# Selecting the other core's rows on GpSimd and transposing them on TensorE in three of four row pairs of a two-layer attention kernel

## The chip, the cores and the metric

The kernel runs on all 8 cores of one Trainium2 chip, one program per core, with no communication between the cores. The metric is the device time in microseconds of the slowest core. Three runs of the kernel before gave 238.07, 237.89 and 238.64 us, median 238.07 us.

## The reference

The program computes two post-norm layers over x of shape (4, 1024, 128). "Cut" here means shortened to what is computed:

```
# layer 0, attention: 8 heads of 128, 2 latent kv groups of width 32, causal
q = x @ wq ; k = (x @ wk_down) @ wk_up ; v = (x @ wv_down) @ wv_up
x = layernorm(x + softmax(causal(q k^T * 128**-0.5)) v @ wo)
# layer 0, ffn: rows of x and columns of rhs rounded to int8 by their absolute maximum
x = layernorm(x + (q8(x) @ q8(rhs)) * scales)
# layer 1, attention: 16 heads of 8, rotary embedding on Q and K, causal
x = layernorm(x + softmax(causal(rope(Q) rope(K)^T / sqrt(8))) V @ W_O^T)
# layer 1, ffn: ternary weights
x = layernorm(x + gelu(x @ tern(W1)^T + b1) @ tern(W2)^T + b2)
```

## The kernel before, in words

**Split over the cores.** Two cores share one batch entry. Its 1024 rows are 8 tiles of 128, in 4 pairs of two tiles (`PAIRS`, index c or s). Both cores compute layer 0 for all 8 tiles, since layer 1 needs keys and values of all rows. In layer 1 each core takes one tile of each pair for itself ("own", tile 0 or 1 of the pair by the core's number) and needs the other only as keys and values. The program is the same on every core, so which tile is "own" comes in as data: `flag` has two columns, 1.0 in the column of the own tile and 0.0 in the other.

**Stages.** Attention work comes in groups (`GROUPS`): eight of layer 0 (pair c, kv group g), then four of layer 1 (pair s). Of each group there are three streams. "max" multiplies queries by keys into a bank `ps_s` on TensorE (L800) and takes the row maxima on VectorE (L1243 on the diagonal, L1246 elsewhere). "exp" multiplies keys by queries with the maximum folded in as extra rows, into `ps_st` (L816), and ScalarE takes the exponential into a ring of 10 `probs` buffers (L848); on the diagonal GpSimd cuts away the upper triangle (L957). "values" multiplies the probabilities into `ps_acc` (L764 and L761 in layer 0, L756 in layer 1).

Everything else is a "round": TensorE fills one of two `ps_pt` banks, and VectorE or ScalarE empties it. After both groups of a pair come the rounds and parts of `TAIL0`: A (transposes, L692), Y (output projection, L698), norm1, QX and FF (the int8 product, L702 and L707), norm2, which is VectorE writing the normalised rows of both tiles to `x2` (L1058), XT, KS, QS, V1 (L713, L717, L720, L723), and then own, rot, hi, lo, heads_hi and heads.

**The part that the change touches.** XT must give `xT1`: in its first 128 columns the transpose of the own tile, in the next 128 that of the other one. `ident_own[:, k, :]` is the identity times `flag[k]`. XT multiplies each tile of `x2` by one of the two masked identities and sums over both tiles, four products in all (L713), each of which the trace shows as two passes. ScalarE copies the bank to `xT1`. KS and QS make the rotary K and Q before the rotation is added up; V1 makes values. The part "own" on GpSimd multiplies both tiles by their flags (L988, twice) and adds them (L990) into `xo`, the own rows in row form, which are needed in Z, two stages later, as the residual. The part "rot" adds up the rotation (L997), "hi" (L911) and "lo" (L1204) split it into two rounded parts, and "heads_hi" and "heads" (L1007) spread the queries out for the heads. Then 24 DMAs (L628, L629, six for each of four units) bring keys and queries to `KF` and `queries`, where the max stream of layer 1 reads them.

**Parts of a norm.** VectorE makes the statistics (L1047, L1050), GpSimd adds epsilon and takes the power -1/2 (L981, L982), VectorE normalises (L1058). The ternary weights are made by GpSimd in ten long operations (L1016 to L1023). SyncE issues the DMAs in order.

**What sets the order.** Each engine runs a fixed list. `engine_orders()` makes it when the program is built: a list scheduler with a cost for each stage (`COST`, in ns), with `HANDOFF` ns from one engine to another, and with an urgency made of the length of what follows plus hand-set terms (`BONUS` by name, `EARLY` by name and index, `HOLDS` for the emptying of a bank). The list is then executed strictly in order on each engine, each item behind its semaphore waits. The costs are not times of the chip; where one is too low, an item stands earlier in its list than its inputs are ready, and what is behind it in the list waits too. `KEEP_WARM` names rounds ahead of which TensorE issues so many matmuls of 128x512 in bf16 into the bank that the round then overwrites (L780); their result is never read.

**Slots of the last feed-forward.** Pairs 0 to 2 are taken through H and gelu together (`MLP_SLOTS`), pair 3 by itself at the end. H is L739, emptied by ScalarE with Gelu (L897); O is L744, emptied by VectorE (L1156). Gelu and Exp live in different tables of ScalarE, loaded at L915 and L918 (the part "exp_back").

## Time and profile before

| what | value |
|---|---|
| median of the three runs | 238.07 us |
| profiled execution | 238.16 us |
| span of its slowest core (core 3) | 236.0 us |
| spans of all eight cores | 232.9 to 236.0 us |
| PE busy | 219.0 us, 93% |
| DVE busy | 170.0 us, 72% |
| ACT busy | 124.2 us, 53% |
| POOL busy | 76.9 us, 33% |

PE is TensorE's matmul side and PEld its weight loads, DVE is VectorE, ACT ScalarE, POOL GpSimd, SP SyncE. Busy time is the union of the instructions' spans; the ends of matmuls are modelled, so a PE row overlaps the next one, and the time from one start to the next tells more than the duration. "The chain" is the view that follows the last instruction back to what released it, step by step. PEclk is the TensorE clock granted, 1.00 being full.

### The profile page before, as it was taken

The page shows a single profiled execution, that of the slowest core. Times are in us where ns is not written, and L with a number is a line of the kernel's source. Part 1 is how long each engine was busy: PE and PEld are TensorE (multiplying, and loading weights), DVE is VectorE, ACT ScalarE, POOL GpSimd, SP SyncE. Part 2 cuts the span into 40 slices and gives each one's busy share as a digit, 9 for nine tenths or more (in the row PEclk, how much of TensorE's full clock was granted, in tenths as well). Part 3 has the DMA queues.
Part 4 walks back from the last instruction along what each step waited for, and adds up shares of the span by engine and source line. Part 5 has one row for each costly group of instructions (what it writes and reads, how often), then busy time and mean ns, then how long its engine had stood idle before and what let it go on. Part 6 is the DMA issues. An engine that isn't in the chain of part 4 may idle for free.

```text
span 236.0 us, 4846 instructions; the slowest of 8 cores (232.9 to 236.0 us)
## 1 busy us (share of the span) xinstructions
PE 219.0 (93%) x1557; PEld 128.1 (54%) x1557; DVE 170.0 (72%) x571; ACT 124.2 (53%) x242; POOL 76.9 (33%) x132
## 2 busy tenths in 40 slices
PE   7898799999999998899899999999899999999892
PEld 4465365655585343483374438567556666554641
DVE  0289998879789999789879849999529886310531
ACT  2233637555146454255545426765486867778720
POOL 8300202031515399925332323325631101130331
PEclk9999999999999999999999999999999999999998
DMA  6920039330000223000232123000023200000000
GB/s 127 315 48 3 0 86 290 96 81 4 1 3 0 60 78 78 1 3 1 67 78 65 40 64 83 22 0 3 3 75 78 55 2 3 3 3 0 21 16 11
DMA packets 9928, 11.59 MB, mean 49 GB/s; under 512 B 2466, under 2 KB 7458, under 8 KB 9762
## 3 DMA queue, kind: packets, MB, share of 16 engines
q1 hardware_dynamic: 9808, 11.06, 17.7%
q0 software_dynamic: 96, 0.23, 0.5%
q8 instruction: 13, 0.21, 0.4%
q14 instruction: 11, 0.09, 0.1%
HBM read 4.59 MB, written 0.26 MB: 21 GB/s over the span
## 4 chain that ended last, share of the span: by engine, by line
PE 67%; DVE 14%; issue 7%; POOL 7%; ACT 3%; POOLq 0%; DVEq 0%; ACTq 0%
PE ps_st L816 14%; PE ps_s L800 13%; PE ps_acc L756 9%; PE ps_acc L764 8%; DVE scratch L1243 4%; PE ps_pt L780 3%; PE ps_pt L687 2%; PE ps_pt L717 2%; PE ps_st L770 2%; PE ps_pt L661 1%; PE ps_pt L739 1%; POOL tern L1016 1%; POOL tern L1018 1%; PE ps_pt L650 1%; PE ps_pt L713 1%
## 5 line engine op out<-in xcount | busy, mean ns | idle before, releaser
L848 ACT ACTIVATE probs<-ps_st 128x512 f32<-128x512 f32 x152 | 85.2, 597 | 50.6 <-PE ps_st L816 50.0
L1243 DVE CUSTOM_DVE_ANT_0 scratch<-ps_s,causal 128x256 bf16<-128x256 f32 (+3 forms) x128 | 63.4, 517 | 7.6 <-PE ps_s L800 6.3
L957 POOL TENSOR_SCALAR_AFFINE_SELECT probs<-probs 128x512 f32<-128x512 f32 (+1 forms) x40 | 21.7, 544 | 102.2 <-ACT probs L848 101.5
L1246 DVE TENSOR_REDUCE mx<-ps_s 128x1 f32<-128x512 f32 x64 | 43.9, 686 | 9.3 <-PE ps_s L800 8.6
L800 PE MATMUL ps_s<-KT,queries 96*128 96x512 f32 (+2 forms) x96 | 33.5, 412 | 1.7 <-DVE mx L1243 1.1
L816 PE MATMUL ps_st<-queries,KF 102*128 102x512 f32 x80 | 33.2, 450 | 1.9 <-ACT probs L848 1.9
L764 PE MATMUL ps_acc<-probs,V 128*64 128x512 f32 x128 | 34.3, 616 | 0.5 <-DVE qr L1088 0.4
L800 PE MATMUL ps_s<-KF,queries 100*128 100x512 f32 (+1 forms) x96 | 31.2, 389 | 0.0
L816 PE MATMUL ps_st<-queries,KT 98*128 98x512 f32 x72 | 27.1, 415 | 0.7 <-DMA queries<-mrow 0.5
L800 PEld LDWEIGHTS ps_s<-KT,queries 96*128 96x128 f32 x96 | 16.9, 191 | 16.1 <-DVE mx L1246 6.3
L756 PE MATMUL ps_acc<-probs,V 128*9 128x128 f32 x640 | 24.8, 274 | 0.0
L800 PEld LDWEIGHTS ps_s<-KF,queries 100*128 100x128 f32 x96 | 16.6, 189 | 9.4 <-DVE mx L1243 4.0
L816 PEld LDWEIGHTS ps_st<-queries,KF 102*128 102x128 f32 x80 | 14.6, 190 | 10.0 <-ACT probs L848 6.5
L756 PEld LDWEIGHTS ps_acc<-probs,V 128*9 128x9 f32 x640 | 13.6, 90 | 10.8 <-issue 7.1
L816 PEld LDWEIGHTS ps_st<-queries,KT 98*128 98x128 f32 x72 | 12.9, 189 | 6.4 <-ACT probs L848 4.7
L855 ACT ACTIVATE OT<-ps_acc 128x512 f32<-128x512 f32 x12 | 7.1, 595 | 11.5 <-PE ps_acc L761 9.6
L981 POOL TENSOR_SCALAR var<-mv 128x2 f32<-128x2 f32 (+1 forms) x16 | 3.8, 238 | 25.7 <-DVE mv L1050 25.5
L764 PEld LDWEIGHTS ps_acc<-probs,V 128*64 128x64 f32 x128 | 6.5, 134 | 9.6 <-issue 8.4
L982 POOL TENSOR_TENSOR rstd<-var,minus_half 128x2 f32<-128x2 f32 (+1 forms) x16 | 10.2, 637 | 1.3
L1243 DVE DVE_READ_ACCUMULATOR2_ANT mx<- 128x1 f32 x128 | 10.6, 82 | 0.1
L661 PE MATMUL ps_pt<-xT,QHLm 128*96 128x256 f32 x32 | 10.0, 448 | 0.5 <-DVE queries L1084 0.3
L780 PE MATMUL ps_pt<-causal,ident_b 128*128 128x512 bf16 x37 | 10.2, 381 | 0.1
(149 smaller groups left out, 278.5 us busy)
## 6 DMA issues: line engine op xcount, KB each, us to landing
queries<-QHLm SPq DMA_DIRECT2D x48, 64.0 KB, 2.0
queries<-QHL SPq DMA_DIRECT2D x24, 64.0 KB, 2.1
KF<-QHL SPq DMA_DIRECT2D x48, 32.0 KB, 1.9
rope<-rope_in SPq DMA_DIRECT2D x1, 1024.0 KB, 10.2
packB<-packB_in SPq DMA_DIRECT2D x1, 965.0 KB, 7.4
xT<-xT_in SPq DMA_DIRECT2D x2, 256.0 KB, 6.4
xr<-xr_in SPq DMA_DIRECT2D x1, 512.0 KB, 12.7
packB<-packB_in SPq DMA_DIRECT2D x1, 512.0 KB, 6.3
```

The lines of the kernel that those rows point to most:

```text
L661: last = pe.matmul(pt[0:SPLIT_ROWS, col(k, PAIR)], wq3[:, g, 2 * jp + k, :], xT[:, PAIR * c:PAIR * c + PAIR], start=True, stop=True)
L756: last = pe.matmul(acc[BLOCK * j:BLOCK * j + HD1 + 1, P * u:P * u + P], V1[:, i, HU * u + j, :], pr[:, P * j:P * j + P], start=(u == 0 and ...
L764: last = pe.matmul(acc[64 * u:64 * u + 64, :], V0[:, i, g, :], pr, start=(i == 0), stop=False, skip_group_check=True, tile_position=(0, 64 ...
L780: pe.matmul(bank(*a)[:, :], ident_b[:, :], causal0[:, 0:256].bitcast(BF16), start=True, stop=True)
L800: pe.matmul(ps_s[m % S_RING][:, 0:wide], q, k, start=True, stop=True).then_inc(s_full, 1)
L816: pe.matmul(out[:, :], k, q, start=True, stop=True).then_inc(st_full, 1)
L848: act.activation(probs[:, e % PROBS_RING, :], ps_st[e % ST_RING][:, :], ACT.Exp, scale=SCALE[GROUPS[E_STEPS[e][0]][0]]).then_inc(st_free, 1)
L855: act.activation(OT[:, G % 2, :], ps_acc[G % ACC_RING][:, :], ACT.Copy).then_inc(acc_free, 1)
L957: return pool.affine_select(out=view, in_=view, compare_op=ALU.is_ge, fill=0.0, base=0, pattern=[[0, heads], [1, P]], channel_multiplier=-1)
L982: pool.tensor_tensor(rstd[:, k, 0:tiles], var[:, k, 0:tiles], minus_half[:, 0:tiles], ALU.pow).then_inc(rstd_ready, 1)
L1243: dve.tensor_tensor_reduce(out=scratch[:, m % 2, 0:w], in0=src, in1=(causal0, causal1)[l][:, 512 - w:512], scale=1.0, scalar=LOWEST, op0=A ...
L1246: dve.reduce_max(dst, src, axis=AX.X).then_inc(s_free, 1)
```

## The change

For pairs 0 to 2 (`BY_POOL = 3`) the part "own" is put ahead of XT, GpSimd also selects the other core's rows (two multiplications by the flags the other way round, and an addition, into `xh`), and XT becomes two transposes by the plain identity, of `xo` and of `xh`. Pair 3 stays as it is. The buffer `others` is used by one pair after the other, so from pair 1 on GpSimd waits for the XT of the pair before ahead of writing it. In the same step the constants of the scheduler and of `KEEP_WARM` are changed.

```diff
+BY_POOL = 3
-HANDOFF = 200
+HANDOFF = 170
 KEEP_WARM = {
-    "F 11": 3, "Z 3": 1, "XT3 3": 10, "H (3, 0)": 1, "O 3": 2, "A1 1": 4, "XT3 0": 2, "Y 0": 4, "A1 3": 1, "H (3, 1)": 1, "XT3 1": 2,
-    "X 4": 5, "FF 0": 1,
+    "F 11": 3, "Z 3": 1, "XT3 3": 10, "H (3, 0)": 1, "A1 1": 4, "XT3 0": 2, "A1 3": 1, "H (3, 1)": 1, "X 4": 5, "X 5": 1, "XT3 1": 1,
+    "QX 3": 2, "Z 0": 2, "F 8": 2, "Y 0": 1, "Z 1": 1,
 }
 COST = {
...
-    "RSB": (('pe', 220), ('dve', 200)), "SUM": (('pe', 110), ('dve', 340)), "X": (('pe', 88), ('act', 160)), "F": (('pe', 430), ('dve', 650)),
+    "RSB": (('pe', 220), ('dve', 200)), "SUM": (('pe', 99), ('dve', 340)), "X": (('pe', 70), ('act', 160)), "F": (('pe', 430), ('dve', 650)),
...
-    "own": (('pool', 1000),), "rot": (('pool', 855),), "hi": (('act', 370),), "lo": (('dve', 645),), "heads": (('pool', 1000),),
-    "heads_hi": (('pool', 1250),), "gelu": (('act', 1350),), "exp_back": (('act', 2025),), "split": (('dve', 480),),
+    "own": (('pool', 1000),), "rot": (('pool', 855),), "hi": (('act', 370),), "lo": (('dve', 645),), "heads": (('pool', 1250),),
+    "heads_hi": (('pool', 1250),), "gelu": (('act', 1350),), "exp_back": (('act', 3037),), "split": (('dve', 480),),
@@ stages
+    if step[1] == "own" and step[2] < BY_POOL:
+        return (("pool", 2100),)
+    if step[1] == "XT" and step[2] < BY_POOL:
+        return (("pe", 220), ("act", 270))
@@ needs_of
-        "XT": lambda: [p("norm2", arg), p("rhs")],
+        "XT": lambda: [p("own", arg)] if arg < BY_POOL else [p("norm2", arg), p("rhs")],
@@ engine_orders
-    chains += [[(kind, name, c) for kind, name in TAIL0] for c in range(PAIRS)]
+    chains += [[(kind, name, c) for kind, name in TAIL0] for c in range(BY_POOL, PAIRS)]
+    for c in range(BY_POOL):
+        tail = [(kind, name, c) for kind, name in TAIL0 if name != "own"]
+        at = tail.index(("round", "XT", c))
+        chains += [tail[:at] + [("part", "own", c)] + tail[at:]]
 BONUS = {
...
-    "KS": 20000, "A": 60000, "FF": 5000, "norm2": -5000, "Y": 9000, "V": 5000, "norm4": 200000, "norm3": 0, "lo": 200000, "heads": -10000,
-    "SUM": -5000, "gelu": 10000, "QX": 60000, "A1": -20000, "XT3": 20000, "own": -10000, "rot": 60000, "take": 20000, "Q": -8000,
-    "hi": -60000, "O": 17000,
+    "KS": 20000, "A": 60000, "FF": 5000, "norm2": -5000, "Y": 9000, "V": 6000, "norm4": 200000, "norm3": 0, "lo": 200000, "heads": -10000,
+    "SUM": -5000, "gelu": 2000, "QX": 60000, "A1": -20000, "XT3": 12000, "own": -10000, "rot": 60000, "take": 20000, "Q": -8000, "hi": 60000,
+    "O": 17000, "heads_hi": -20000, "rhs": -8000,
 }
 EARLY = {
-    "gelu 0": 20000, "norm4 1": -1000, "exp 10": -300, "out 1": -300, "gelu 3": 3000, "WQ 0": -1000, "norm4 3": 60000, "SUM 0": -60000,
-    "values 10": -1000, "max 9": 3000, "KS 1": -1000, "A1 2": 20000,
+    "gelu 0": 20000, "norm4 1": -1000, "exp 10": -300, "out 1": -300, "gelu 3": 3000, "WQ 0": 2000, "norm4 3": 60000, "SUM 0": -60000,
+    "values 10": -1000, "max 9": 3000, "KS 1": -1000, "A1 2": 20000, "ternary (1, 0)": -1000, "Z 3": 300, "QD (1, 1, 1)": -300, "max 6": 300,
+    "QS (3, 3)": 300, "Y 3": 8000, "QX 1": 300, "split 5": -60000,
 }
-HOLDS = 200000
+HOLDS = 60000
+        others = sb("others", [P, 2, D])
+        xh = sb("xh", [P, D])
@@ TensorE
+                elif name == "XT" and arg < BY_POOL:
+                    pe.wait_ge(xo_done, arg + 1)
+                    pe.transpose(pt[:, col(0)], xo[:, arg, :], ident[:, :])
+                    last = pe.transpose(pt[:, col(1)], xh[:, :], ident[:, :])
                 elif name == "XT":
                     pe.wait_ge(x2_done, arg + 1)
                     pe.wait_ge(own_done, 1)
@@ GpSimd, part "own"
                     for t in range(2):
                         last = pool.tensor_scalar(halves[:, t, :], x2[:, s % 2, t, :], parts["flag"][:, t:t + 1], None, ALU.mult)
                     then(last)
+                    if s < BY_POOL:
+                        if s:
+                            pool.wait_ge(*full("XT", s - 1))
+                        for t in range(2):
+                            last = pool.tensor_scalar(others[:, t, :], x2[:, s % 2, t, :], parts["flag"][:, 1 - t:2 - t], None, ALU.mult)
+                        then(last)
+                        then(pool.tensor_tensor(xh[:, :], others[:, 0, :], others[:, 1, :], ALU.add))
                     then(pool.tensor_tensor(xo[:, s, :], halves[:, 0, :], halves[:, 1, :], ALU.add))
                     pool.sem_inc(xo_done, 1)
```

## Rows read from the trace of the kernel before

**Rows 1.** Busy time by stretch: window, then each engine (x instructions), clock, DMA.

```profile
60.00:80.00 20.00, 19.96 (x103) 11.68 (x101) 17.27 (x59) 8.61 (x18) 8.17 (x14) 1.00 0.05 10
80.00:100.00 20.00, 17.69 (x82) 8.90 (x83) 17.98 (x50) 8.77 (x17) 16.89 (x18) 1.00 0.21 55
140.00:160.00 20.00, 19.91 (x211) 13.10 (x211) 18.62 (x65) 12.57 (x24) 5.83 (x11) 1.00 0.13 33
```

**Rows 2.** The chain that ended last, pieces: start us, us, what.

```profile
47.20 0.88 PE ps_pt L780 x4
63.98 0.89 PE ps_pt L713 x8
97.33 0.65 POOL probs L957
119.09 1.01 PE ps_pt L713 x8
217.42 1.28 ACT L918
219.96 0.89 PE ps_pt L744 x8
230.28 0.60 PE ps_pt L780 x2
230.89 0.91 PE ps_pt L744 x8
```

**Rows 3.** Timeline at XT of pair 0: start us, us, engine, line, operation.

```profile
62.23 1.20 POOL L988 TENSOR_SCALAR halves<-x,packB 128x128 f32<-128x128 f32 x2 [0.82 <-DVE x L1058]
63.52 0.46 POOL L990 TENSOR_TENSOR xo<-halves 128x128 f32<-128x128 f32 x1
63.82 1.05 PE L713 MATMUL ps_pt<-ident_own,x 128*128 128x128 f32 x8
64.71 0.60 PE L687 MATMUL ps_pt<-ident,OT 128*128 128x128 f32 x4
65.06 0.60 PE L800 MATMUL ps_s<-KT,queries 96*128 96x256 f32 x2
```

**Rows 4.** Timeline at the norms and XT of pairs 0 and 1.

```profile
52.94 0.59 DVE L1058 TENSOR_SCALAR x<-r,mv,rstd 128x128 f32<-128x128 f32 x2
94.44 1.28 POOL L1019 TENSOR_TENSOR tern<-tern 128x512 f32<-128x512 f32 x1
94.72 1.56 DVE L1058 TENSOR_SCALAR x<-r,mv,rstd 128x128 f32<-128x128 f32 x2
96.38 1.13 PE L713 MATMUL ps_pt<-ident_own,x 128*128 128x128 f32 x8 [0.84 <-issue]
99.22 1.20 POOL L988 TENSOR_SCALAR halves<-x,packB 128x128 f32<-128x128 f32 x2 [0.21 <-POOL packB L1023]
```

**Rows 5.** Timeline of ScalarE and TensorE at the end.

```profile
219.46 0.50 PE L816 MATMUL ps_st<-queries,KF 102*128 102x512 f32 x1 [1.49 <-ACT probs L848]
228.91 1.75 ACT L897 ACTIVATE QHL<-ps_pt,packB 128x128 f32<-128x128 f32 x4 [0.64 <-PE ps_pt L739]
```

**Rows 6.** Timeline: keys and queries of pairs 1 and 2 to layer 1.

```profile
111.67 0.57 SPq L628 DMA_DIRECT2D KF<-QHL  x1
123.25 0.49 PE L800 MATMUL ps_s<-KF,queries 100*128 100x512 f32 x1
129.57 2.16 POOL L1007 TENSOR_TENSOR QHLm<-QHL,packB 128x512 fp32r<-128x512 f32 x2 [4.30 <-DMA queries<-QHLm]
131.81 0.53 SPq L628 DMA_DIRECT2D KF<-QHL  x1
132.38 0.58 SPq L629 DMA_DIRECT2D queries<-QHLm  x1
139.09 0.86 PE L800 MATMUL ps_s<-KF,queries 100*128 100x512 f32 x3
```

**Rows 7.** The page's DMA issues: count, KB each, us to landing.

```profile
queries<-QHLm SPq DMA_DIRECT2D x48, 64.0 KB, 2.0
```

## The prediction

> **What bounds the kernel now.** I read the busy time by stretch first, then the chain of waits, then the timeline at each place that the diff touches. The stretches show TensorE busy for 19.96 of 20 us at 60 to 80 and for 19.91 at 140 to 160, with VectorE close behind (17.27 and 18.62), and a dip of TensorE to 17.69 at 80 to 100, where GpSimd is at 16.89 [rows 1]. So TensorE is the bound in the places of the first and third XT, VectorE is a near second, and in the 20 us around the second XT GpSimd is one too. The chain agrees: it runs through XT of pairs 0 and 2 (0.89 and 1.01 us), but at pair 1 it is on GpSimd until 97.33 + 0.65 [rows 2]. The profiled execution took 238.16 us, its slowest core 236.0, so 2.2 us lie around the span; it is 0.09 above the median of 238.07, which I use as the base.
>
> **XT on TensorE.** Removed are four products, eight passes, per pair. From the start of L713 to that of what follows it 0.89 us pass at pair 0 (63.82 to 64.71). Added are two transposes of the same size by the plain identity. Four such transposes (L687) take 0.35 us from start to start (64.71 to 65.06) [rows 3], two 0.18; elsewhere the pitch is nearer 0.11 each, so I take 0.24. Saved: 0.65 us a pair, 1.95 us in three. Two of the three lie on the chain [rows 2]: 1.3 us. The one of pair 1 does not; it is worth 0 to 0.65, and I take 0.2, since it is GpSimd that ends the wait there. Together -1.5, with bounds of 0 (VectorE, at 93% of its stretch, takes all of it back) and -1.95.
>
> **The two fillers ahead of O of pair 3.** They go. Before, they start at 230.28, and the eight passes of O come at 230.89 [rows 2]. O needs the four gelu outputs of ScalarE, four in 1.75 us from 228.91, so the last comes at 230.66 [rows 5], and the third one some 0.44 earlier, at 230.22. Without the fillers, O's first six passes (0.11 us each, from 0.91 over eight [rows 2]) run from about 230.3 to 231.0, and the last two end at 231.2 or 231.3, against 231.8 before. Nothing after that covers it: VectorE, GpSimd and the output DMA follow in a row. I take -0.4, bounds -0.2 and -0.6.
>
> **Other fillers.** Outside O, five go (three at Y 0, one at XT3 1, one at FF 0) and eight come (two each at QX 3, Z 0 and F 8, one each at X 5 and Z 1). One costs 0.22 us (0.88 for four at 47.20, on the chain) [rows 2]. That is -1.1 and +1.76, net +0.66; some of the new ones fill a wait, some make one. I take +0.5, bounds -0.7 and +1.8.
>
> **The return from Gelu to Exp.** The scheduler's cost of exp_back rises by half. Before, ScalarE loads the Exp table at 217.42 for 1.28 us, and TensorE stands 1.49 us before the next keys-by-queries product at 219.46; only behind that comes O of the next pair, 0.89 us, which needs nothing of the table [rows 2, 5]. With a table that the scheduler thinks is later, O is likely to be put into the gap. Worth 0.89 if it does, 0 if the list keeps its order; I take -0.6.
>
> **Longer "own" on GpSimd.** Before, it takes 1.29 us from the start of the first multiplication to that of the addition and 0.46 for the addition, 1.75 us [rows 3], and XT does not wait for it. After, it is two of each, 2 x 1.29 + 2 x 0.46 plus a semaphore, 3.5 us, and XT waits. The chain KS, QS, rot, lo, heads, DMAs therefore starts 3.5 us later behind x2, in each of three pairs. That is hidden if TensorE's list puts other work there. But the scheduler counts 2.1 us for it, so XT may stand up to 1.4 us too early, and TensorE's exp, max and values queued behind it wait too, and with them ScalarE and VectorE. Bounds 0 and 3 x 1.4 = 4.2. I take +0.3, near the lower one: the cost of "own" was 0.75 us too low before, at no price that the chain shows, and two stretches out of three have GpSimd at 8.17 and 5.83 of 20 us [rows 1]. The wait for the XT of the pair before costs nothing: the second and third XT start at 96.38 and 119.09 [rows 2, 4], so 22 us apart, the first two further. At pair 3 nothing changes here.
>
> **GpSimd against VectorE.** Two normalisations on VectorE take 0.59 us at 52.94, and 1.56 at 94.72, where a two-input operation of GpSimd runs from 94.44 for 1.28; the first of them ends only after it [rows 4]. The change adds 5.2 us of GpSimd work (three times 1.75), six multiplications and three additions. Most of VectorE's operations there read a PSUM bank and show no such stretching. If one in each pair is caught for half an operation of 0.6 us it is 0.9 us of VectorE, mostly with TensorE as the bound: I take +0.1, bounds 0 and 1.0. The Trainium skill ("GPSIMD Engine Reference", section "1. Specifications") says that GpSimd's SBUF interface is shared with VectorE and contends with its two-port modes and two-input operations, which speaks against this change; the trace agrees, with 1.56 us against 0.59. Were every pair to pay the full 0.97 of that row, it would be +2.9 instead of +0.1.
>
> **The new order.** HANDOFF, HOLDS, and the terms of hi, gelu and heads_hi reorder all lists. No row prices that. A better order can win back part of the 17 us in which TensorE is idle (236.0 less 219.0 busy), a worse one adds to them; the nearest sizes are the 2.3 us that TensorE is idle at 80 to 100 [rows 1] and the 1.49 at the table load [rows 5], so I take 0 with bounds of -1.7 and +1.7.
>
> **Sum.** -1.5 - 0.4 + 0.5 - 0.6 + 0.3 + 0.1 = -1.6 us: 238.07 - 1.6 = 236.5 us. By itself, this case lies between 235.6 and 237.3.
>
> **Rivals.**
>
> *GpSimd's queue at pair 1 (slower).* x2 of pair 1 is ready at 96.28 and XT starts at 96.38, but GpSimd starts "own" only at 99.22, since ternary operations and masks are ahead of it [rows 4]. If that stays, XT follows at 99.22 + 3.5 = 102.7, 6.3 us later. The first key DMA of pair 1 moves from 111.67 to 118.0; a unit is six DMAs of 0.62 us, landing 2.0 us after the last [rows 6, 7], so it is there at 123.7, against a first use at 123.25 [rows 6]: 0.4 late. GpSimd's L1007 of pair 2, which already waits 4.30 us for pair 1's DMAs, moves to 135.9, and pair 2's first unit lands at 138.1 + 3.1 + 0.6 + 2.0 = 143.8, against a use at about 139.6 [rows 6]: TensorE stands 4.2 us. VectorE has slack later on to win back some 1 us of that. So 236.5 - 0.3 + 3.2 = 239.4 us. It decides from a stand of 1.9 us on. For it: the bonus of own stays at -10000. Against: XT now hangs on own, so its urgency rises with what follows, and the lists can change places.
>
> *The freed time is hidden.* VectorE, at 86 to 93% in those stretches [rows 1], ends the next wait, and fillers and the new order cancel the rest; only O stays: 238.07 - 0.4 + 0.3 = 238.0 us.
>
> *The order gives more.* All of XT (-1.95), the table gap (-0.9) and 1 us of the idle time at 80 to 100 by a better placing of the ternary work: 238.07 - 1.95 - 0.4 - 0.9 + 0.5 - 1.0 + 0.4 = 234.7 us.
>
> *The clock.* If TensorE's clock fell from 2.4 to 1.2 GHz for transposes in place of products, and stayed there for the work behind it, of the size of two of the old XT (2 x 0.89 us [rows 2]) in each pair, that would double: 236.5 + 3 x 1.8 = 241.9 us. Against it: the clock is 1.00 in all stretches shown, with 48 transposes of L687 among them [rows 1, 3]. The Trainium skill ("TensorE: Matmul & The Clock Gate", section "Part 4: PE-mode transpose") says that transposes do not count as activity that brings the full clock; the trace has too few in a row to contradict it, and in three pairs only six transposes come in.
>
> **Chances.** The forecast (faster by 0.7 to 2.4 us) 0.51, the better order 0.15, hidden 0.17, GpSimd's queue 0.15, the clock 0.02. A measurement of this kernel tells about 0.3%, 0.7 us, from no change. Faster 0.51 + 0.15 = 0.66, same 0.17, slower 0.17. The range runs from 234.6, under the better order, to 239.4, the slower rival: outside lie the clock, and some 0.15 of the tails of both.
>
> **What would show it.** Right: L713 with 8 passes instead of 32; two transposes with a pitch of some 0.11 us in three places and no wait of TensorE over 0.5 us ahead of them; L744 of pair 3 right behind the last gelu; no wait of over a microsecond behind the second table load; GpSimd at about 82 us. Wrong: TensorE or its weight loads waiting for GpSimd's L990 or for the DMAs of L628 and L629, a later first key DMA of pair 1 with a max stream that stands, or a chain that has as much of TensorE in it as before at the same time.

## The result: 241.06 us, slower by 1.2%

The changed kernel takes 241.06 us (median of 4 runs, 240.03 to 241.61), the kernel before 237.98 beside it: a ratio of 1.0124 with a 95% interval of 1.008 to 1.0167. The prediction of 236.5 us, faster, is wrong, and the time lies outside its range (234.6 to 239.4).

The profiled execution took 240.03 us. Its cores, each with span and mean granted clock of TensorE:

```profile
core 0: 238.3 us, clock 0.985
...
core 3: 238.0 us, clock 0.995
...
core 7: 234.5 us, clock 0.996
```

The mean clock is below 1 on every core. On cores 3, 4 and 7 the loss lies behind 230 us only, where TensorE has little or nothing left to do (core 7 has a clock of 1.00 up to 230 us). Stretches of core 0, to be held against [rows 1] (window, then PE, PEld, DVE, ACT, POOL with instructions, clock, DMA share, GB/s):

```profile
60.00:80.00 20.00, 19.70 (x99) 10.85 (x97) 17.30 (x57) 10.54 (x21) 7.26 (x14) 1.00 0.02 5
80.00:100.00 20.00, 19.57 (x99) 11.44 (x99) 18.73 (x57) 10.25 (x21) 8.69 (x14) 1.00 0.13 32
120.00:140.00 20.00, 18.27 (x68) 8.22 (x67) 10.66 (x33) 7.89 (x16) 15.59 (x17) 0.83 0.22 55
140.00:160.00 20.00, 18.61 (x190) 12.48 (x189) 18.09 (x64) 10.36 (x22) 8.84 (x15) 1.00 0.25 61
```

The row of the kernel before (core 3) for the third of them:

```profile
120.00:140.00 20.00, 19.73 (x88) 9.73 (x89) 15.24 (x53) 9.05 (x18) 5.17 (x8) 1.00 0.25 64
```

The dip of TensorE at 80 to 100 is gone (17.69 before, 19.57 now), and another one stands at 120 to 140: TensorE is busy for 18.27 us in place of 19.73, and part of that at half its clock (0.83 in the mean); VectorE works 10.66 of 20 us in place of 15.24, GpSimd 15.59 in place of 5.17. The timeline of core 0 there (start us, us, engine, line, operation, [idle before <- releaser]):

```profile
112.47 1.20 POOL L1004 TENSOR_SCALAR halves<-x,packB 128x128 f32<-128x128 f32 x2 [0.52 <-DVE x L1081]
113.76 1.18 POOL L1010 TENSOR_SCALAR others<-x,packB 128x128 f32<-128x128 f32 x2
116.36 1.04 POOL L1030 TENSOR_TENSOR QHLm<-QHL,packB 128x512 fp32r<-128x512 f32 x1 [0.35 <-POOL xo L1013]
117.48 0.53 SPq L640 DMA_DIRECT2D KF<-QHL  x1
117.61 1.57 POOL L1039 TENSOR_SCALAR tern<-packB,wsc 128x512 f32<-128x512 f32 x1 [0.21 <-POOL QHLm L1030]
123.46 1.00 POOL L1020 TENSOR_TENSOR krot<-packA 128x384 f32<-128x384 f32 x1
123.99 0.94 PE L816 MATMUL ps_s<-KF,queries 100*128 100x512 f32 x3 [1.11 <-issue]
124.49 0.52 ACT L927 ACTIVATE QHL<-krot 128x384 fp32r<-128x384 f32 x1 [2.63 <-POOL krot L1020]
125.55 0.80 PE L832 MATMUL ps_st<-queries,KT 98*128 98x512 f32 x1 [0.62 <-ACT probs L864]
126.28 1.97 PE L780 MATMUL ps_acc<-probs,V 128*64 128x512 f32 x4
129.76 1.98 PE L780 MATMUL ps_acc<-probs,V 128*64 128x512 f32 x4
132.76 1.08 PE L780 MATMUL ps_acc<-probs,V 128*64 128x512 f32 x4
```

Read it from the top. The first key DMA of pair 1 goes out at 117.48 (111.67 before [rows 6], on a core that got to its first max product 2.1 us later; counted from there it is 106.3 against 98.4). Two things hold it back. GpSimd makes the longer own of pair 2 ahead of the heads of pair 1, which end at 117.40. The other is seen in what SyncE waited for at 110 to 120 us (waits: us in total, times, longest):

```profile
SPq L627 <- ACT mrow L852: 7.7, 1, 7.7
SPq L640 <- POOLq L1032: 0.7, 1, 0.7
```

L627 sends a row of maxima for the queries of layer 0 (`queries<-mrow`), in pairs of DMAs, and SyncE issues its DMAs strictly in order. Before, the keys of pair 1 stand behind the 8th such pair, issued at 110.34 on core 3; now they stand behind the 9th, for which SyncE waits 7.7 us, until 115.33. Only then does it wait for the heads, for 0.7 us. So the heads alone hold the keys for 0.7 us. Then four ternary operations stand ahead of rot of pair 2 (krot, 123.46), and ScalarE waits 2.63 us for it with its next exp queued behind. TensorE waits 1.11 us ahead of its first product with the new keys; the trace names no releaser for it, and the last DMA of the unit was issued at 121.78, 2.2 us before. After that stand four values products take 1.97 us twice, in place of 1.08: the clock is at half (1.2 of 2.4 GHz; 0.53 in the window 125 to 130), and back to full by 132.76. The chain that ended last runs through GpSimd from 116.36 to 124.47.

**How the time comes together.** It is the slowest of eight cores, plus some 2 us (1.7 in this execution, 2.2 in that of before). I split each core's span at two VectorE instructions: A, from the start to the first max; B, from there to the last normalisation; C, from there to the end. All from the timelines of the eight cores; the medians are over cores, "least" is the fastest core.

| kernel | A, least to most | B least | B median | C |
|---|---|---|---|---|
| before | 9.8 to 13.2 | 220.5 | 221.0 | 2.3 |
| changed | 10.1 to 12.3 | 221.5 | 222.8 | 2.8 to 3.2 |
| new constants, old code (e2) | 10.3 to 13.1 | 220.2 | 220.2 | 2.3 |
| new lists, old code (e4) | 9.5 to 11.9 | 221.0 | 222.4 | 2.3 |
| transposes only (e5, again f5) | 10.0 to 13.8 | 219.9 | 220.2, 221.5 | 2.3 |
| same, filled at XT 1 (f6) | 10.0 to 12.0 | 219.9 | 220.1 | 2.3 |

A belongs to no kernel: the first max starts 9.5 to 11.2 or 11.7 to 13.8 us after the start of a core, whatever the kernel. The least B repeats: 219.9 in both e5 and f5, 221.5 and 221.6 in the changed kernel and in f1, which adds eight tiny writes. A core that loses the clock within B is 1 to 3 us behind. Other cores aren't all as fast as the fastest, either: in the kernel before, those without such a loss lie at 220.5 to 221.3. Two losses of the change are seen at once: B (1.0 us on the fastest core, 1.8 on the median one) and C (0.5 to 0.9).

The median B of the new lists has a source that is not the clock. From the first max to the 9th exp it is 32.7 us on all eight cores of before, 32.3 on the fastest ones of e4 and of the changed kernel, but 33.0 and 33.2 on two cores of the changed kernel and 33.0 to 33.9 on five of e4. Here are core 0 and then core 3 of the changed kernel, both at full clock:

```profile
40.00:45.00 5.00, 4.98 (x31) 3.37 (x28) 4.93 (x21) 3.53 (x8) 0.00 (x0) 1.00 0.32 80
40.00:45.00 5.00, 4.36 (x25) 2.69 (x25) 4.16 (x17) 1.61 (x4) 0.00 (x0) 1.00 0.45 108
```

On core 3 TensorE stands 0.83 us ahead of a max product of layer 0 at 40.64. What it waits for the trace doesn't name, and no run tried it.

### The profile page after: what moved, and what is told of

Same layout as the page of the kernel before. It is cut to its first block, busy times and chain, and to the rows that moved or that the text cites. A ratio compares the mean times of both kernels' runs of the same rounds, so it can differ in the third digit from the quotient of the medians.

```text
span 238.3 us, 4819 instructions; the slowest of 8 cores (234.5 to 238.3 us)
## 1 busy us (share of the span) xinstructions
PE 219.7 (92%) x1540; PEld 124.7 (52%) x1540; DVE 166.5 (70%) x571; ACT 123.5 (52%) x242; POOL 81.8 (34%) x141
## 4 chain that ended last, share of the span: by engine, by line
PE 62%; DVE 15%; issue 8%; POOL 7%; ACT 4%; DMA 2%; POOLq 0%; SPq 0%; DVEq 0%; ACTq 0%
PE ps_s L816 14%; PE ps_st L832 14%; PE ps_acc L780 9%; PE ps_acc L772 8%; DVE scratch L1266 4%; DMA xT<-xT_in 2%; ACT probs L864 2%; DVE x L1081 1%; PE ps_pt L699 1%; PE ps_pt L796 1%; PE ps_pt L755 1%; PE ps_pt L662 1%; PE ps_pt L733 1%; PE ps_pt L710 1%; PE ps_acc L777 1%
## 5 line engine op out<-in xcount | busy, mean ns | idle before, releaser
L864 ACT ACTIVATE probs<-ps_st 128x512 f32<-128x512 f32 x152 | 84.1, 595 | 51.0 <-PE ps_st L832 50.6
L1266 DVE CUSTOM_DVE_ANT_0 scratch<-ps_s,causal 128x256 bf16<-128x256 f32 (+3 forms) x128 | 63.2, 517 | 13.2 <-PE ps_s L816 12.4
L973 POOL TENSOR_SCALAR_AFFINE_SELECT probs<-probs 128x512 f32<-128x512 f32 (+1 forms) x40 | 22.0, 552 | 95.0 <-ACT probs L864 94.1
L780 PE MATMUL ps_acc<-probs,V 128*64 128x512 f32 x128 | 36.3, 647 | 0.0
L816 PE MATMUL ps_s<-KF,queries 100*128 100x512 f32 (+1 forms) x96 | 33.9, 402 | 2.5 <-issue 1.1
L816 PE MATMUL ps_s<-KT,queries 96*128 96x512 f32 (+2 forms) x96 | 32.9, 407 | 1.2 <-DVE mx L1266 0.6
L832 PE MATMUL ps_st<-queries,KF 102*128 102x512 f32 x80 | 33.2, 444 | 0.8 <-ACT probs L864 0.8
L832 PE MATMUL ps_st<-queries,KT 98*128 98x512 f32 x72 | 26.5, 422 | 1.2 <-ACT probs L864 0.6
L816 PEld LDWEIGHTS ps_s<-KT,queries 96*128 96x128 f32 x96 | 16.7, 190 | 15.6 <-DVE mx L1266 7.6
L832 PEld LDWEIGHTS ps_st<-queries,KT 98*128 98x128 f32 x72 | 13.1, 197 | 5.5 <-ACT probs L864 3.7
L871 ACT ACTIVATE OT<-ps_acc 128x512 f32<-128x512 f32 x12 | 7.2, 597 | 16.8 <-PE ps_acc L777 13.1
L796 PE MATMUL ps_pt<-causal,ident_b 128*128 128x512 bf16 x38 | 10.9, 382 | 0.3 <-ACT xT L852 0.3
L998 POOL TENSOR_TENSOR rstd<-var,minus_half 128x2 f32<-128x2 f32 (+1 forms) x16 | 10.3, 642 | 1.3
L1179 DVE TENSOR_TENSOR tern<-ps_pt,tern 128x128 f32<-128x128 f32 x4 | 1.2, 290 | 11.8 <-PE ps_pt L760 11.8
```

Of the source, the lines that this page charges most:

```text
L780: last = pe.matmul(acc[64 * u:64 * u + 64, :], V0[:, i, g, :], pr, start=(i == 0), stop=False, skip_group_check=True, tile_position=(0, 64 ...
L796: pe.matmul(bank(*a)[:, :], ident_b[:, :], causal0[:, 0:256].bitcast(BF16), start=True, stop=True)
L816: pe.matmul(ps_s[m % S_RING][:, 0:wide], q, k, start=True, stop=True).then_inc(s_full, 1)
L832: pe.matmul(out[:, :], k, q, start=True, stop=True).then_inc(st_full, 1)
L864: act.activation(probs[:, e % PROBS_RING, :], ps_st[e % ST_RING][:, :], ACT.Exp, scale=SCALE[GROUPS[E_STEPS[e][0]][0]]).then_inc(st_free, 1)
L871: act.activation(OT[:, G % 2, :], ps_acc[G % ACC_RING][:, :], ACT.Copy).then_inc(acc_free, 1)
```

## The experiments

Ratios are to the kernel before on the same chip, with 95% intervals.

**Code and order apart.** e1 has the new code and the old constants (its scheduler re-orders); e2 the new constants and `BY_POOL = 0`; e3 the new code with every engine's list as before; e4 the old XT and own with exactly the changed kernel's lists.

```diff
 e1, e3: HANDOFF, KEEP_WARM, COST, BONUS, EARLY, HOLDS of the kernel before
 e2: -BY_POOL = 3
     +BY_POOL = 0
 e3: +PLAN_POOL = 0   # the scheduler's part uses this one
 e4: +PLAN_POOL = 3
     -BY_POOL = 3
     +BY_POOL = 0     # the kernel's part
```

> The changed kernel with every constant of the scheduler and of KEEP_WARM as before; only BY_POOL = 3, with its costs for own and XT and its place of own ahead of XT, stays. The scheduler makes a new order from that. Theory A (the new constants are what costs: they put XT of pair 0 at 75 us instead of 64 and pair 0's key DMAs at 90 instead of 77, from which the late keys of pair 1 and the stand of VectorE at 114 to 125 follow): 236 to 238 us. Theory B (the longer own on GpSimd ahead of heads of the pair before, and ahead of XT, costs under any constants): 240 us or more. If both weigh, 238.5 to 240.

> The changed kernel with BY_POOL = 0, so XT is four products everywhere and own stands behind V1 in the chain as before, with all the new constants. Theory A (constants): 240 us or more, with key DMAs of pair 1 late. Theory B (own on GpSimd): 237 to 238.5 us, as before. The scheduler is chaotic, so a third theory C is that any re-ordering moves the time by 1 to 2 us either way: then this run can lie anywhere in 236 to 241, and only the two runs with a fixed order tell.

> Each engine's list exactly as before (old constants, order made as if BY_POOL were 0), but own selects both tiles and XT is two transposes in pairs 0 to 2. XT of pair 1 then stands at its old place in TensorE's list, where x2 was ready at 96.3 us, while own ends at 99.2 + 3.5 = 102.7. Theory A (order costs, the code gains): XT 0 waits 2 us, XT 1 waits 6 us, XT 2 waits 3.5 us on TensorE in line, less 3 x 0.65, so 243 to 247 us. If the waits are absorbed by the slack of the streams, 237 to 240.

> Each engine's list exactly as in the changed kernel (own ahead of XT, new constants), but XT is the four masked products and own selects only its own tile, 1.75 us instead of 3.5. Theory A (the order costs, not the length of own): 240.5 to 242 us, that is the changed kernel's time plus up to 2 us of TensorE. Theory B (the length of own costs): 238 to 239.5 us, since heads of pair 1 then run 1.75 us earlier and the stand before the keys of pair 1 shrinks from about 11 us by that much, and TensorE's clock stays at its upper level.

Measured: e1 256.03 us, 1.0757 [1.070, 1.0814]; e2 238.28, 0.9993 [0.9968, 1.0019]; e3 252.34, 1.0593 [1.0564, 1.0622]; e4 239.81, 1.0065 [1.0037, 1.0093]. What TensorE waited for at XT in e3, core 0 (waits: us in total, times, longest):

```profile
PE ps_pt L722 <- POOLq L1014: 13.0, 3, 7.4
```

So XT behind own, in the old list, costs 14 us, most of it in three waits; all eight cores have a mean clock of only 0.951 to 0.971 there, so a part of it is clock. That is more than I expected (243 to 247 us). The constants alone do nothing, but with the new code they matter: with the old ones the scheduler's order (e1) is worse than the old lists. The changed kernel is at 1.0124 because the new order takes back nearly all of those 14 us; that order costs 0.65% (1.5 us) with the old code, between the two ranges that I had expected for e4, and the new code on it costs the rest, 0.6% (1.4 us).

**The two halves of the code apart, in the order before.** e5: XT of pairs 0 to 2 as two transposes of the x2 tiles by the plain identity, nothing selected (own and other rows change places on every second core). e6: own also makes `xh`, which nobody reads.

```diff
 e5, f5:
+                    if arg < 3:
+                        for t in range(2):
+                            last = pe.transpose(pt[:, col(t)], x2[:, arg % 2, t, :], ident[:, :])
+                    else:
 e6 (GpSimd, own, pairs 0 to 2):
+                            last = pool.tensor_scalar(others[:, t, :], x2[:, s % 2, t, :], parts["flag"][:, 1 - t:2 - t], None, ALU.mult)
+                        then(last)
+                        then(pool.tensor_tensor(xh[:, :], others[:, 0, :], others[:, 1, :], ALU.add))
```

> The kernel before with its own order; XT of pairs 0 to 2 is two transposes of the two tiles of x2 as they stand, and no engine selects: the part left out is the choice of the own tile, so on every second core own and other are exchanged in xT1. It measures the term 'XT on TensorE' by itself. The prediction said -1.5 us with bounds of 0 and -1.95. If TensorE's time counts: 236.2 to 237.0 us. If VectorE or a later wait takes it back: 237.7 to 238.5.

> The kernel before with its own order and XT, but own of pairs 0 to 2 also makes the other tile (two multiplications, one addition, 1.75 us more on GpSimd each), which nobody reads. It tells the cost of GpSimd's time alone, without XT waiting for it. If only the wait of XT costs: 237.8 to 238.6 us. If the port or GpSimd's queue costs by itself: up to 240.

Measured: e5 239.59 us, 1.0048 [1.0018, 1.0078]; e6 238.66, 1.0006 [0.9986, 1.0026]. GpSimd's work by itself costs nothing that the time can tell; B is that of before (220.5 and 221.0), and C is 2.6 on all cores in place of 2.3. The transposes by themselves, with no wait added, made the kernel slower, above both ranges that I had expected. I had no explanation then; it came from the next three.

**Why shorter XT is slower.** e9 makes each transpose of e5 four times, so that TensorE is as long in them as before. e10 keeps two transposes and puts three filler products (0.66 us) ahead. f5 is e5 again, f6 has the fillers at XT 1 only.

```diff
 e9:
+                            for _ in range(4):
+                                last = pe.transpose(...)
 e10 (f6: 3 if arg == 1 else 0):
+                        for _ in range(3):
+                            pe.matmul(pt[:, :], ident_b[:, :], causal0[:, 0:256].bitcast(BF16), start=True, stop=True)
```

> The kernel before, all lists as before, the three XT as transposes by the plain identity as in the run with transposes only, but each transpose made four times: TensorE spends as long in them as in the eight masked passes (8 x 0.11 us). The run with two transposes took 1.0048 of before. If it is the shorter TensorE time that disturbs what follows (transfers and VectorE's operations falling elsewhere), this one is back at 0.999 to 1.001 of before. If transposes as such cost (a clock that does not see them as work, now 24 in place of 6), it is at 1.005 or above, and more cores show a clock below 1.00 than the 26% of before.

> The same two transposes, with three filler products (0.22 us each) ahead of them in TensorE's list, so that TensorE is busy as long as with the masked products, and with products instead of transposes. If the loss of the run with transposes only comes from the shorter time or from thinner activity, this is 0.999 to 1.001 of before, and the share of cores below full clock is back from 45% to some 26%. If it comes from the own and the other half having changed places on every second core, or from the transposes as such, it stays near 1.005.

> The run with two unselected transposes in place of the eight passes, once more. It had 1.0048 [1.0018, 1.0078] with 45% of the cores below full clock; a profile showed the full-clock cores 0.6 us faster than before and one core 3 us slower. If that is a property of the kernel it is 1.003 to 1.006 again; if it was chance in which cores lost the clock, it is 0.997 to 1.001.

> The two unselected transposes in all three places, with three filler products (0.66 us) put back at XT of pair 1 only. If the half clock behind XT 1 is the whole loss of the run with transposes alone (1.004 to 1.005), it is gone, and what is left are some 0.5 us of XT 0 and the little of XT 2: 0.997 to 0.999 of before, with the share of cores below full clock back at some 25%. If the loss is spread over other places, it is 1.002 to 1.004.

Measured: e9 238.32 us, 1.0004 [0.9987, 1.0021]; e10 238.22, 1.0001 [0.9978, 1.0024]; f5 239.88, 1.004 [1.0006, 1.0074]; f6 237.61, 0.9977 [0.9952, 1.0002]. The place is behind XT of pair 1. Here are two cores of f5, in its profiled execution, core 1 ahead of core 6. First TensorE's timeline of core 1 and its stretches (columns as above):

```profile
94.69 0.41 PE L713 MATMUL ps_pt<-ident,x 128*128 128x128 f32 x2 [0.85 <-issue]
96.42 1.33 PE L768 MATMUL ps_acc<-probs,V 128*64 128x512 f32 x4 [0.51 <-POOL probs L961]
98.54 2.08 PE L721 MATMUL ps_pt<-packA,packB 128*128 128x256 f32 x4
```

```profile
92.00:96.00 4.00, 2.92 (x11) 1.05 (x10) 4.00 (x11) 0.86 (x2) 3.77 (x5) 1.00 0.07 18
96.00:100.00 4.00, 3.58 (x12) 1.90 (x13) 0.87 (x3) 1.19 (x2) 2.98 (x5) 0.64 0.00 0
```

Then the same of core 6, which is 2.0 us ahead, so its stretches are taken 2 us earlier:

```profile
92.66 0.41 PE L713 MATMUL ps_pt<-ident,x 128*128 128x128 f32 x2 [0.86 <-issue]
94.40 1.08 PE L768 MATMUL ps_acc<-probs,V 128*64 128x512 f32 x4 [0.51 <-POOL probs L961]
95.84 1.13 PE L721 MATMUL ps_pt<-packA,packB 128*128 128x256 f32 x4
```

```profile
90.00:94.00 4.00, 2.89 (x11) 0.99 (x9) 4.00 (x9) 0.82 (x3) 3.77 (x5) 1.00 0.08 18
94.00:98.00 4.00, 3.60 (x20) 2.47 (x21) 1.69 (x5) 1.18 (x2) 2.97 (x5) 1.00 0.00 0
```

The same instructions with the same idle times (0.85 and 0.51 us, with only short work between) run on both. In the first stretch both do the same (TensorE 2.92 and 2.89 of 4 us). On core 1 the clock then falls to half: L721 takes 2.08 us against 1.13. From the start of the 37th exp of ScalarE to that of the 49th, which spans this place, it is 20.9 us on four cores of f5 and on one of e5, and 19.3 or 19.4 on every other core of both and on all eight of before, e9, e10 and f6. So each fall costs 1.6 us, and with eight cores the slowest is likely to have one. The others gain: B is 219.9 on the fastest, against 220.5 before, 0.6 us. f6 keeps that gain (B median 220.1) and loses the fall; its time, 0.9977, is just not clear of 1. That the fall costs this much is shown; why some cores fall and others don't, at the same activity, stays open.

e9 also bears on the rival of the clock. It has 24 transposes where before had products, for the same time on TensorE, and it costs nothing, with 29% of its core spans below a clock of 0.995, against 23% of the kernel before beside it and 45% in e5. (That share is a weak measure: e2 has 49% and loses nothing, since a fall ahead of the first max or at the very end counts as well.) The Trainium skill ("TensorE: Matmul & The Clock Gate", section "Part 4: PE-mode transpose") says that a transpose does not count as TensorE being busy in the same way, so that full clock does not set in for it; groups of eight of them, among products, do not show that here.

**The dip at 120 to 140.** e7 puts heads of pair 1 ahead of own of pair 2 in GpSimd's list of the changed kernel; e11 does that and puts rot 2 ahead of the third ternary step; e8 puts six fillers ahead of the max product that waits for the keys; f3 lets the scheduler place XT 0 early, with own at its true cost.

```diff
 e7, e11:  +ahead("pool", ("part", "heads", 1), ("part", "own", 2))
 e11:      +ahead("pool", ("part", "rot", 2), ("part", "ternary", (0, 2)))
 e8:       +if (G, u, j, k0) == (NG0 + 1, 0, 0, 0):
           +    for _ in range(6):
           +        pe.matmul(ps_s[m % S_RING][:, :], ident_b[:, :], causal0[:, 0:256].bitcast(BF16), start=True, stop=True)
 f3:       -        return (("pool", 2100),)
           +        return (("pool", 3500),)
           +EARLY = {"XT 0": 20000, ...
```

> The changed kernel with one item moved in GpSimd's list: heads of pair 1 ahead of own of pair 2. If the stand before pair 1's keys comes from the 3.5 us of own ahead of heads, the first key DMA of pair 1 moves from 117.5 to about 114, the gap of VectorE shrinks by 2 to 3 us, XT of pair 2 starts 1.1 us later, and the time is 239 to 240 us. If the gap is set by rot and the ternary operations instead, TensorE still stands at 125 and the time stays at 240.5 to 241.5.

> The changed kernel with six fillers of 128x512 in bf16 ahead of the first max product of pair 1, behind its buffer wait and ahead of its wait for keys. They cost TensorE 1.3 us, of which 1.1 is a gap. If the loss is mostly the drop of the clock to about 0.5 that follows the gap on three cores of the profile, the clock stays at 1.00 there and the slowest core gains 2 to 3 us: 238 to 239. If the loss is the late keys themselves, 240.5 to 241.5.

> The changed kernel with two steps of GpSimd's list moved: heads of pair 1 ahead of own of pair 2 (alone this gave 0.3% back), and rot of pair 2 ahead of the last of the three ternary steps that stand ahead of it. If ScalarE's stand at hi of pair 2 (2.6 us, it waits for rot 2 while exp 67 stands behind it) and with it the half clock behind 124 us carry the rest of the loss, the stand shrinks by 1 to 2 us and the kernel comes to 237.5 to 239, 0.998 to 1.003 of before. If the rest lies in the order as a whole, it stays at 240, 1.008.

> The changed kernel, re-ordered by its own scheduler with XT of pair 0 made urgent and own counted at 3500 in place of 2100: the scheduler puts XT of pair 0 some 9 us earlier. If the late keys of pair 1 are what holds the changed kernel, its first max product of pair 1 comes 2 us or more earlier than 114.7 us after the first max, and the time falls to 238 to 240. If every order that the scheduler finds around the longer own is worse, as its own count says (218.1 against 215.5), the time is 242 to 244.

Measured: e7 240.17 us, 1.0092 [1.0058, 1.0127]; e8 242.21, 1.0151 [1.0095, 1.0208]; e11 240.9, 1.0139 [1.0093, 1.0184]; f3 244.93, 1.0268 [1.0223, 1.0313]. e8 and f3 lie above everything that I had expected for them.

To see where time is won and lost I read, from each core's timeline, the start of the n-th exp of ScalarE after the first max (fastest core, us; row 64 is the 64th after the first exp, which is the 65th):

| exp after the first | before | e4 | changed | e7 | e11 | f3 |
|---|---|---|---|---|---|---|
| 24th | 58.1 | 53.3 | 53.3 | 53.2 | 53.3 | 53.2 |
| 64th | 115.1 | 108.5 | 106.7 | 107.6 | 107.7 | 107.1 |
| 72nd | 129.2 | 122.9 | 123.4 | 122.9 | 123.5 | 118.5 |
| 96th | 157.2 | 161.1 | 161.4 | 161.0 | 161.7 | 161.8 |
| last | 206.8 | 208.5 | 209.0 | 208.5 | 209.2 | 211.5 |

Between e4 and the changed kernel only the code differs. By the 64th exp the new code is 1.8 us ahead: nearly the 1.95 that three XT can give. By the 72nd it is 0.5 behind. So the time was freed, and spent again in the dip.

The time from the 65th exp to the 73rd shows what is in it: 14.1 us on all cores of before, 14.4 or 14.5 on all of e4, 16.7 on five cores of the changed kernel and 18.9 on the three whose clock falls at 125 us. So 2.2 us are waits, on every core, and another 2.2 the half clock, on some.

e7 has 15.3 on all eight, and no fall. It is 0.9 us ahead of e4 by the 64th exp and level with it at the 72nd and at the last one: the freed time is hidden there, no more. But its keys don't come earlier, though I had expected some 3.5 us. Counted from the first max and on the fastest core, the first key DMA of pair 1 goes out at 106.5 us, against 106.2 in the changed kernel, though the heads are ready 4.7 us ahead of it. What SyncE waited for in e7, core 3, at 110 to 120 us:

```profile
SPq L637 <- ACT mrow L862: 8.7, 1, 8.7
```

So in e7 it is the place of the keys behind the rows of maxima in SyncE's list that sets their start; no run moved them in that list alone.

e8 has 16.7 on all eight: the fillers do prevent the fall here, but four of its cores fall later, from the 97th to the 105th exp (6.9 to 8.7 us in place of 5.7 or 5.8), a place where three cores of e4 fall as well, and none of before (6.1 or 6.2 on all).

In e11 ScalarE's wait for krot is 0.39 us in place of 2.63, and the time does not follow; that theory of mine (the wait at hi 2 as the rest of the loss) fell. Four of its cores, among them the three slowest, lose 1.5 us between the 57th and the 65th exp, ahead of the dip, to a fall of the clock (0.79 on core 7 from 112 to 120 us, 1.00 on core 0).

f3 brings the keys of pair 1 out 5.5 us earlier (100.7 in place of 106.2 on the fastest core) and is 4.9 us ahead at the 72nd exp, and all of it is gone by the 96th. Behind that it loses 2 us more against the changed kernel, and there the clock is down on all eight cores (0.61 to 0.82 from 168 to 178 us). So earlier keys alone don't save the time; but f3 is a new order everywhere, so it doesn't tell what they are worth in the changed kernel's. What remains is the order as a whole: the last exp comes 1.7 us later than before even on the fastest core of e4, and of this B keeps 0.5 us. Which of its many moves costs that was not tried one by one; on the median core e4 loses 1.4 us of B, the rest of it in the place at 40 us and in falls of the clock from 171 us on (cores 0, 3 and 6).

**The end.** In the changed kernel the last output DMA lands late. The DMA view of core 0's last 4 us, of the changed kernel and then of f1 (queue: packets, MB, share; then the issue: count, KB, us to landing):

```profile
q1 hardware_dynamic: 144, 0.07, 4.0%
q14 instruction: 1, 0.01, 0.3%
out<-x SPq DMA_DIRECT2D x1, 64.0 KB, 2.4
```

```profile
q1 hardware_dynamic: 144, 0.07, 3.4%
out<-x SPq DMA_DIRECT2D x1, 64.0 KB, 1.5
```

A block of instructions is fetched (8192 bytes) 1.3 us after the last output DMA is issued, on one of the 16 DMA engines that carry it; 15 parts are there after 1.53 us, the one of that engine after 2.45. GpSimd's program has grown by some ten instructions, and the kernel before has no such fetch near its end; in e3, which has the same growth in the old list, it comes 6.4 us ahead of that DMA, and C is 2.3. To test it, f1 gives GpSimd of the changed kernel eight tiny writes more, f2 that of the kernel before ten, where it idles anyway; f4 is e7 with the eight.

```diff
+                    if e == 118:
+                        for n in range(8):          # f2: 10
+                            pool.memset(spare[:, n:n + 1], 0.0)
                     pool.wait_ge(st_free, e + 1)
```

> The changed kernel with eight tiny writes (128x1) more on GpSimd at a place where it idles for 3.8 us. If the 8 KB instruction transfer beside the last output DMA is what makes its landing take 2.4 us in place of 1.5, it now comes earlier: landing 1.5 us on every core, and the time falls by 0.8 us, from 241.0 to 240.2. If the transfer has nothing to do with it, the landing stays at 2.4 and the time at 241.

> The kernel before with ten such tiny writes on GpSimd, hidden in an idle stretch. If the instruction transfer is the cause, it now falls beside the last output DMA: landing about 2.4 us in place of 1.5, and 238.9 in place of 238.1, 1.003. If ten instructions don't bring it there (one more or less moves it by more than a microsecond), the landing stays 1.5 and the time 1.000.

> The changed kernel with heads of pair 1 ahead of own of pair 2 and the eight tiny writes of GpSimd. The first alone had 1.0092 of before; the second makes the last landing 1.5 us in place of 2.4 and should give 0.7 us of that back: 1.006. If the cores that lose the clock set the time whatever the end does, it stays at 1.009.

Measured: f1 241.55 us, 1.0129 [1.0086, 1.0172]; f2 239.09, 1.0022 [1.0, 1.0045]; f4 240.0, 1.0077 [1.0048, 1.0107]. In the profiles it is plain: C is 2.3 us on all cores of f1 and f4 (one at 2.4), and 2.8 to 3.2 on all of f2. In the time it is at the edge of what can be told: f2 has the sign and about the size; f4 is 0.15% under e7; f1 shows nothing of the 0.8 us that I expected; its slowest core in the profile (core 1, clock 0.982) is one that lost the clock. The Trainium skill ("Runtime: NRT & Kernel Launch", section "Instruction fetch mechanics") says that the cost of crossing from one block of 16 KiB of instructions to the next is mostly hidden. The fetch here is one packet of 8192 bytes, and it isn't hidden where the last output waits beside it (landing after 2.45 us in place of 1.53).

**The fillers ahead of O of pair 3.** e12 is the kernel before without them.

```diff
-"O 3": 2,
```

> The kernel before without the two filler products ahead of O of pair 3, no list changed. My prediction had this at -0.4 us (bounds -0.2 and -0.6): 237.6 against 238.0, 0.998. If the fillers only filled a wait for ScalarE's last gelu, or held the clock up for the end, it is 1.000 to 1.002.

Measured: 238.21 us, 0.9996 [0.9978, 1.0014]. In the profile, B is 220.1 on the fastest core against 220.5: 0.3 us, too small for the time to tell.

## Why the prediction was wrong

The step that failed first is the largest term, XT on TensorE at -1.5 us: the time was freed and did not reach the end. The second is that XT's new wait and the lists that make room for it stood in the sum at +0.3 and 0, and they cost 1.5 us (e4). Of the measured 1.24%, those 1.5 us are 0.65, and the rest, 1.4 us, is the new code on the new lists: 0.5 to 0.9 us of it at the end (C), and some 0.5 in B. Term by term:

- **XT on TensorE, -1.5 us: wrong in what becomes of it.** The duration was right within 0.1 us. Here are the transposes of pair 0 in the changed kernel:

```profile
65.48 0.46 POOL L1013 TENSOR_TENSOR xo<-halves 128x128 f32<-128x128 f32 x1
75.31 0.30 PE L722 MATMUL ps_pt<-ident,xo 128*128 128x128 f32 x1
75.45 0.27 PE L723 MATMUL ps_pt<-ident,xh 128*128 128x128 f32 x1
```

  The pitch is 0.14 us (0.11 elsewhere), and what follows starts at 75.65, 0.34 us behind the first (0.24 taken). But the sum counted 0.65 us for every pair that bounds. In the order before, it is 0.6 us in all, on cores at full clock, and above nothing in the time: +1.1 and +0.9 us (e5, f5), since the freed time opens a hole behind XT 1 in which cores lose the clock. In the new order it is 1.8 us by the 64th exp, and nothing by the 72nd. The bound that I gave for the case that VectorE takes all of it back, 0, was not high enough.
- **The new order, 0 (bounds -1.7 and +1.7): missed by 1.5 us.** e4 measured 239.81 against 238.38 beside it (1.0065), inside the bounds. I had treated the lists as a free parameter that could as well be better. They weren't free: XT 0 stands at 75.31 though `xo` is ready at 65.94, and the order gives room to a dependency that costs 14 us without it (e3).
- **Longer own and the waits for it, +0.3 (bounds 0 and 4.2): the term was taken from the wrong side.** In the old list the waits cost 13.0 us by the row, three times the upper bound, which had only the mis-sized cost in the scheduler and not the place in the list. In the new list the price shows as the order (1.5 us); whether the 2.2 us of waits in the dip belong to it as well stays open, since e7 takes own of pair 2 out of the way of the heads and the keys come no earlier. The direct wait is as small as I said:

```profile
94.28 0.30 PE L722 MATMUL ps_pt<-ident,xo 128*128 128x128 f32 x1 [0.26 <-POOLq L1014]
```

- **Own's duration, 3.5 us: right.** 90.54 to 94.1 at pair 1. GpSimd is at 81.8 us, as said (82).
- **GpSimd against VectorE, +0.1: right within what can be seen.** e6 has all of the added work and costs 0.06%, not resolved from nothing (its C is 0.3 us longer, which the term did not mean).
- **Other fillers, +0.5, and the return to Exp, -0.6.** The constants alone give 0.9993 (e2), with both of these, without the fillers at O 3, and in an order of their own. So the sum of all of that is near nothing, and what each was worth isn't told apart; but the second did not come as told. The changed kernel has O still behind the gap, and the load costs what it did [rows 5]:

```profile
216.49 1.28 ACT L934
217.98 0.49 ACT probs L864
218.52 0.50 PE ps_st L832
...
221.25 0.89 PE ps_pt L760 x8
```

  From the load's start to the next keys-by-queries product it is 2.03 us, 2.04 before (217.42 to 219.46). That raising a cost in the scheduler would fill the gap was a guess, and a wrong one.
- **The fillers at O 3, -0.4: right in place, and nearly in size.** From the last gelu's end to VectorE's sum it was 1.16 us (230.66 to 231.82) and is 0.81 (232.35 to 233.16). The two ends are of these rows of the changed kernel:

```profile
230.60 1.75 ACT L913 ACTIVATE QHL<-ps_pt,packB 128x128 f32<-128x128 f32 x4 [0.64 <-PE ps_pt L755]
233.16 0.29 DVE L1179 TENSOR_TENSOR tern<-ps_pt,tern 128x128 f32<-128x128 f32 x1 [3.90 <-PE ps_pt L760]
```

- **What no term held:** the fetch of instructions at the end (0.5 to 0.9 us in the profile) and the cores that lose the clock. The first could not be read from before, which has none there. The second could: its page has the slowest core as the time, and TensorE's weakest stretch at 80 to 100 [rows 1], where an XT was about to be made shorter.

Of the rivals, the one of GpSimd's queue at pair 1 had the sign and the place, for another reason. It gave 118.0 for the first key DMA of pair 1 and 123.7 for unit 0; they are 117.48 and 123.99. That they agree so well is luck: the two cores differ by 2.1 us in their first max, and counted from there they are 1.5 and 2.3 us later than it said. And its cause was own of pair 1 behind ternary work; in fact own of pair 1 starts right behind its norm (90.54, after 0.22 us of idle time), and what delays the keys is the order: the DMAs ahead of them in SyncE's list until 116.8, and the heads behind own of pair 2 for 0.7 us more. Its price of 4.2 us at pair 2 did not come, and its 239.4 is 1.7 below the time. The clock rival had a cause of the right kind with a wrong reason (transposes as such, which e9 speaks against); the half clock came where TensorE was thin and stood, as with the 1.97 us values at 126.28.

## What to carry to other kernels

Before counting time taken off an engine as won, look at what that engine does just before and just after: where it is already thin, the freed time is idle, and on TensorE the idle time can cost the clock for a while (1.6 us a fall at XT 1, 2.2 in the dip), which on eight cores the slowest one pays. When a change makes a step wait for an engine that was not in its path, price the wait in the list as it stands (13 us here), and take whatever a new order gives back as repayment, never as a gain. To compare versions of a kernel that runs on many cores, split each core's span at fixed instructions and compare fastest and median core for each part: the fastest core's part repeated within 0.1 us here, so differences of 0.3 us that the total hides can be seen. And ask each engine's queue what it waited for, the DMA queue's too, before blaming the step that stands ahead in another list.

No version that does the whole computation beats the kernel before by more than can be measured; e12 (0.9996) and e2 (0.9993) equal it.

## What the runs showed of the hardware

- Two cores with the same instructions and the same idle times can differ: one falls to half clock (L721 2.08 us), the other doesn't (1.13). Ahead of both falls shown here TensorE stood twice with little work between (0.85 and 0.51 us at XT 1; 1.11 and 0.62 us at 124 to 125.55 in the changed kernel).
- A fetch of 8 KB of instructions beside an output DMA of 64 KB makes one of its 16 parts land late (2.45 in place of 1.53 us on core 0 of the changed kernel; C is 0.5 to 0.9 us longer over the cores), and eight or ten tiny GpSimd instructions in an idle stretch decide whether that happens at the end of the kernel (f1, f2).
- The time from a core's start to its first max product is 9.5 to 11.2 or 11.7 to 13.8 us over all profiles, on cores with identical instructions; it decides in part which core is the slowest.
